# VectorE makes the first sequence's gate weights, in the fourth unit of a Mamba and expert-gate kernel

**Profiler page.** The page is one execution under the profiler, slowest core; times in us unless marked ns, Lnnn a source line. Parts: engine busy times, 40 slices in busy tenths (PEclk is TensorE's granted clock), DMA queues, the critical chain, the costliest instruction groups (busy, mean ns, idle before and its releaser), DMA issues.

```text
span 328.5 us, 4547 instructions; the slowest of 8 cores (325.3 to 328.5 us)
## 1 busy us (share of the span) xinstructions
PE 286.3 (87%) x1539; PEld 233.0 (71%) x1539; DVE 273.0 (83%) x330; ACT 225.9 (69%) x518; POOL 268.5 (82%) x174
## 2 busy tenths in 40 slices
PE   8899688599977889998779999698999889899895
PEld 7776427488764777875667887587878678687674
DVE  1488796989999999999969999999999878246573
ACT  5477649897787986959798577887388327445670
POOL 4691599999999999999999999999999909610263
PEclk9999959899998999999999999987999999999999
DMA  6974980303124042111304152130340000000100
GB/s 163 307 232 67 253 255 14 131 0 132 35 95 128 0 130 68 64 73 58 129 0 130 16 179 58 71 129 1 131 113 0 2 0 2 0 0 2 49 3 32
DMA packets 10194, 26.70 MB, mean 81 GB/s; under 512 B 1205, under 2 KB 3640, under 8 KB 10042
## 3 DMA queue, kind: packets, MB, share of 16 engines
q1 hardware_dynamic: 10166, 26.41, 26.4%
q10 hardware_dynamic: 4, 0.00, 0.0%
HBM read 25.75 MB, written 0.66 MB: 80 GB/s over the span
## 4 chain that ended last, share of the span: by engine, by line
DVE 25%; PE 23%; ACT 18%; POOL 17%; issue 13%; DMA 3%; DVEq 0%; POOLq 0%; ACTq 0%
DVE decay_ps L1505 11%; POOL h L596 10%; ACT decay_ps L851 7%; DVE h L1505 6%; POOL h L608 5%; PE decay_ps L1271 4%; PE work_ps L1187 3%; PE y_ps L1173 3%; DMA bc_all<-bc_scratch 2%; DVE xi L1489 2%; ACT L737 2%; PE decay_ps L1322 2%; PE work_ps L1233 2%; DVE h L1518 2%; ACT dt L822 1%
## 5 line engine op out<-in xcount | busy, mean ns | idle before, releaser
L596 POOL TENSOR_TENSOR h<-u,bc_all 128x1024 f32<-128x1024 f32 x63 | 147.5, 2361 | 11.3 <-DVE h L1718 10.8
L1173 PE MATMUL y_ps<-h,ident 128*128 128x256 f32 x512 | 124.8, 393 | 7.5 <-POOL h L608 4.8
L1173 PEld LDWEIGHTS y_ps<-h,ident 128*128 128x128 f32 x512 | 97.8, 197 | 23.3 <-POOL h L608 6.5
L851 ACT ACTIVATE decay_ps<-dt,neg_a 128x255 f32<-128x255 f32 x256 | 105.7, 459 | 3.0 <-DVE h L1505 3.0
L1505 DVE TENSOR_TENSOR_SCAN decay_ps<-decay_ps,h 128x1024 f32<-128x1024 f32 x36 | 82.2, 2282 | 4.0 <-ACT decay_ps L851 3.9
L1505 DVE TENSOR_TENSOR_SCAN h<-decay_ps,h 128x1024 f32<-128x1024 f32 x28 | 63.9, 2281 | 3.0 <-ACT decay_ps L851 2.9
L608 POOL TENSOR_TENSOR h<-h,bc_all 128x1024 f32<-128x1024 f32 x28 | 66.2, 2369 | 0.0
L1518 DVE TENSOR_TENSOR h<-decay_ps,bc_all 128x1024 f32<-128x1024 f32 x36 | 44.1, 1225 | 2.4
L640 POOL TENSOR_TENSOR h<-first_picked,h 128x512 bf16<-128x512 f32 x8 | 11.1, 1404 | 27.5 <-ACT h L913 27.5
L849 ACT ACTIVATE decay_ps<-zeros 128x4 f32<-128x4 f32 x40 | 6.9, 174 | 37.8 <-DVE h L1518 37.7
L1104 PE MATMUL work_ps<-h_t,in_w_sb 128*128 128x256 f32 x112 | 26.1, 382 | 3.0 <-ACT dt L822 1.7
(11 more groups left out here) (190 smaller groups left out, 380.0 us busy)
## 6 DMA issues: line engine op xcount, KB each, us to landing
bc_all<-bc_scratch SPq DMA_DIRECT2D x32, 512.0 KB, 4.5
in_w_sb<-in_w_dram SPq DMA_DIRECT2D x4, 512.0 KB, 12.2
h<-wmod_dram SPq DMA_DIRECT2D x1, 1024.0 KB, 14.3
out_w_sb<-out_w_dram SPq DMA_DIRECT2D x1, 1024.0 KB
xproj_sb<-xproj_dram SPq DMA_DIRECT2D x1, 640.0 KB, 11.7
x_buf<-x_dram SPq DMA_DIRECT2D x2, 256.0 KB, 6.8
h<-wmod_dram SPq DMA_DIRECT2D x1, 512.0 KB, 6.6
dt_w_sb<-dt_w_dram SPq DMA_DIRECT2D x1, 512.0 KB, 12.1
```

The source lines that it names most:

```text
L596: pool.tensor_tensor(states(s), u[d][:, j:j + 1, :].broadcast_to([P, SQ, T]), b_all[:, q % 2], ALU.mult).then_inc(w_done, 1)
L851: last = act.activation(decay_ps[:, k % 2, i, lo:hi], dt[d][:, j, lo:hi], ACT.Exp, scale=neg_a[:, d, j, SQ * q + i:SQ * q + i + 1])
L1173: last = pe.matmul(y_ps[:, j, :], ident[:], states(s)[:, i, :], start=False, stop=(q == NQ - 1 and i == SQ - 1), skip_group_check=True)
```

**Starting point.**

| | before |
|---|---|
| median of 3 runs | 330.69 us (330.3 to 333.61) |
| profiled execution, its own time | 330.32 us |
| its span, the slowest core | 328.5 us |
| VectorE (DVE) busy | 273.0 us, 83% |
| GpSimd (POOL) busy | 268.5 us, 82% |
| TensorE (PE) busy | 286.3 us, 87% |
| ScalarE (ACT) busy | 225.9 us, 69% |

**Reference program.**

```python
def step(h, inp):                                  # selective scan
    dt_t, B_t, C_t, x_t = inp
    h = jnp.exp(dt_t[..., None] * A) * h + (dt_t * x_t)[..., None] * B_t[:, None, :]
    y = jnp.einsum('bds,bs->bd', h, C_t)
    return (h, y)
...
y = _selective_scan(xi, dt, Bm, Cm, A, D) * jax.nn.silu(z)
r = fwd + jnp.flip(bwd, 1) + h                     # both directions, norm, projection
...
logits = jnp.clip(xt @ gate_w.T, -50.0, 50.0)
top_w, top_idx = jax.lax.top_k(logits, TOP_K)      # TOP_K = 2
rw = jax.nn.softmax(top_w, axis=-1)                # the gate weights
vals = jnp.einsum('tk,tks->ts', rw, weighted[top_idx])
contrib = jax.ops.segment_sum((xt[:, cols] * vals).T, rows, num_segments=H)
out = xt @ W.T + contrib.T
```

**Modification.**

`weigh_gates` of GpSimd goes away. VectorE calls its own `weigh_gates(0)` where it called `share_out(0)`, which that function holds, and this call moves from step 59 to step 62 (`share`, 27 to 30). `gates2` is no longer read.

```diff
-BACK_AT = dict(..., gates=22, gap=27, share=27, gates2=30, ..., turn_gate=31, copy_gate=39, value=32, product=33)
+BACK_AT = dict(..., gates=22, gap=27, share=30, gates2=30, ..., turn_gate=31, copy_gate=39, value=32, product=33)
...
-            def weigh_gates():
-
-                count = [0]
-
-                def after(ins):
-                    count[0] += 1
-                    ins.then_inc(gate_chain, 1)
-                    pool.wait_ge(gate_chain, count[0])
-
-                pool.wait_ge(share_made, 1)
-                after(pool.tensor_tensor(odds[:], odds[:], odds_left[:], ALU.subtract))
-                after(pool.tensor_tensor(gate[:, 0], odds[:], share[:, :, None].broadcast_to([P, TT, E]), ALU.mult))
-                for i in range(SPLIT):
-                    after(pool.tensor_copy(gate_part[:, i], gate[:, i % 2]))
-                    if i + 1 < SPLIT:
-                        after(pool.tensor_tensor(gate[:, (i + 1) % 2], gate[:, i % 2], gate_part[:, i], ALU.subtract))
-                for i in range(SPLIT):
-                    dst = parts_of(gates)[:, :, :, i, :]
-                    last = pool.tensor_copy(dst, gate_part[:, i, :, None, :].broadcast_to([P, TT, SPLIT, E]))
-                last.then_inc(gate_ready, 1)
-
...
-                if back_now(s, "gates2") == 0:
-                    weigh_gates()
...
                 if back_now(s, "share") == 0:
-                    share_out(0)
+                    weigh_gates(0)
```

More of the change, by code:

```diff
@@ L79 @@
 EXPERT_AT = dict(max=10, exp=12, scale=12, scaled=17, turn=18, copy=18, mix=(20, 22, 22, 23), weigh=25, part=(28, 34, 36), rest=(29, 35), turn_w=(38, 38, 39, 39), copy_w=(39, 40, 41, 41))
-BACK_AT = dict(join=(10, 10), stats=(11, 12), factors=(12, 13), norm=(13, 14), turn=(11, 13), affine=(14, 15), attention=(13, 14), residual=(15, 15), factors2=(17, 17), norm2=(18, 19), turn2=(17, 18), affine2=(18, 19), cut=19, rest=19, cut2=23, rest2=22, logits=(20, 20), gates=22, gap=27, share=27, gates2=30, pick=24, copy_pick=25, turn_gate=31, copy_gate=39, value=32, product=33)
+BACK_AT = dict(join=(10, 10), stats=(11, 12), factors=(12, 13), norm=(13, 14), turn=(11, 13), affine=(14, 15), attention=(13, 14), residual=(15, 15), factors2=(17, 17), norm2=(18, 19), turn2=(17, 18), affine2=(18, 19), cut=19, rest=19, cut2=23, rest2=22, logits=(20, 20), gates=22, gap=27, share=30, gates2=30, pick=24, copy_pick=25, turn_gate=31, copy_gate=39, value=32, product=33)
 BY_VECTOR = (21, 41, 45, 55)
```

**After the run.** Change in run time: +1.1%.

The changed kernel takes 333.81 us (median of 4 runs, 333.67 us the fastest) against 330.82 us for the kernel before (median of 4 runs). The ratio is 1.011, with a 95% interval of 1.0094 to 1.0127: it is slower by a little over 1%.

A forecast was written before the change was run, and what follows sets the result against it. TensorE, working in program order without a gap up to the last sum, was taken as the bound; gates delaying it 2.1 us move the end by about 2.1 us (0.6%), to 332.8 us, range 331.6 to 334.1 us.

The forecast's parts named there:

- TensorE is held at the transpose, and the sum of state 59 starts 2.1 us later: Fourth unit, step 63: gates come at about 260.0 us, so the sum starts at about 260.5 us, not 258.39 us.
- VectorE needs 2.1 us for the gates: Behind the C product of state 62: 2.1 us with the reciprocal, as for the second sequence; 0.1 us saved earlier.
- GpSimd's 2.5 us buy nothing: Fourth unit: GpSimd is relieved of 251.18 to 253.71 us, without gain, since the gates hold TensorE by then.
- The product of state 63 comes later but in time: End of the scans: scan 63 and its product come 2 us later; the last sum needs that product at about 269 us.
- The tail moves along as a whole: After the last sum, which releases the gating of y and the whole tail: the end moves by about 2.1 us.
- The idle stretch might cost TensorE some clock, half a microsecond or so: At the gate transpose: a wait of 3 us might cost half a microsecond or so of clock, allowed for in the range.
- The other side, 329.5 us without a wait at the gates: VectorE is earlier or the gates do not hold TensorE; the 1.15 us wait for GpSimd goes: about 329.5 us.

**Why the prediction was right in the mechanism and wrong in the size.**

The main cause, shown: VectorE comes to the gate weights behind the C product of state 62, TensorE stands at their transpose, which is ahead of the sum of state 59 in its program, and waits 3.3 us there. That costs 2.0 us on every core. Behind this wait the granted clock falls to one half on five of eight cores (six in a second execution), on three of these eleven while TensorE still stands idle and on eight 0.1 to 1.3 us after it has begun again, and that costs those cores 1.5 to 3.0 us more. The slowest core sets the time, and it was a core with a fall in both executions; the span grew by 3.4 us. With TensorE kept busy by 13 matmuls of zeros ahead of the transpose the clock stayed at full speed, all cores paid 2.0 us, and the kernel took 331.9 us (median), 1.8 us over the kernel before, where the changed kernel beside it took 333.4 us.

Point by point:

- *TensorE is held at the transpose, and the sum of state 59 starts 2.1 us later.* Right. Measured from the end of the C product of state 62, the sum starts 2.55 us behind it; the forecast had 2.53 us. The cost was 2.0 us on the three cores whose clock held, and on all eight with TensorE kept busy.
- *VectorE needs 2.1 us for the gates.* Right in the number, and in part by luck: 256.22 to 258.48 us, 2.26 us, a little more than the 2.1 us it took for the second sequence. GpSimd happened to end its product at 256.58 us, just ahead of VectorE's first TENSOR_SCALAR at 256.65 us. With the same work at step 59, beside a running GpSimd, three of these small instructions took 6.3 us more and the kernel took 338.3 us; the forecast had not asked what GpSimd runs meanwhile.
- *GpSimd's 2.5 us buy nothing.* Right: the product of state 59 was ready early, the 1.15 us wait for it vanished, and the wait for the gates covered it. GpSimd then stood idle for 4.17 us ahead of its last product.
- *The product of state 63 comes later but in time.* Right: in core 4 it ends at 260.75 + 2.35 = 263.1 us and its sum starts at 270.49 us.
- *The tail moves along as a whole.* Right: 60.2 us before and after.
- *The idle stretch might cost TensorE some clock, half a microsecond or so.* Here the prediction failed: this term was too small, and it stood in the range but not in the 332.8 us. It measured 1.5 to 1.7 us on nine of the eleven cores that had it and 3.0 us on the two on which the clock fell 0.8 to 0.9 us ahead of the transpose; and the metric takes the worst of eight cores. 2.0 us plus 1.5 us is over 1% of 330.7 us, and slower by over 1% had been given a chance of only 0.13. The trace of the kernel before had the price; it stands below this list.
- *The other side, 329.5 us without a wait at the gates.* Did not happen; with the transpose moved one step behind the sum of state 59 the best cores were still 1.0 us slower than before, since TensorE then waited 1.6 us at the transpose and 0.6 us at the matmuls that follow it.

The price of a fall, in core 6 of the kernel before, at 213 us: TensorE had waited 3.00 us for ScalarE ahead of another transpose. Its timeline, then its stretch, with the granted clock of 0.50 behind the five engines:

```profile
213.31 0.66 PE L1201 MATMUL work_ps<-ident,late 128*128 128x128 f32 x2 [3.00 <-ACT late L870]
213.76 3.12 PE L1173 MATMUL y_ps<-h,ident 128*128 128x256 f32 x8
...
214.00:216.00 2.00, 2.00 (x6) 1.55 (x6) 1.97 (x2) 2.00 (x6) 2.00 (x2) 0.50 0.00 0
```

The transpose took 0.66 us and not 0.41 us, the sum 3.12 us and not 1.89 us: 1.5 us for a fall. All eight cores waited 2.99 to 3.54 us there, and the clock fell on all eight. Of the five slices of the span before with a clock under 9 tenths, one (41 to 49 us) stands at 5, and not at 8 or 7 as the section on the profile before has it.

The Trainium skill, "TensorE: Matmul & The Clock Gate", section "What's actually happening", says that the array's clock has two states, 2.4 GHz when it has been busy and 1.2 GHz when it has been idle, and that the activity monitor runs free of the kernel, so that the moment of a change varies from run to run. The traces agree in both: from 255 to 265 us the clock was 1.00 or 0.50 on every core of the kernel before and of the changed kernel (a stretch between is a mean), and the changed kernel had the same wait of 3.31 us with the fall on core 5 and without it on core 1.

**What to carry to other kernels.**

Before work is moved to an engine with room, look up who takes its result next and what stands behind that consumer in its program: a small result that comes late to a transpose early in TensorE's order holds everything behind it, however much time the relieved engine gains. On many cores, count an idle stretch of TensorE at the price of the unlucky core: the fall came on five or six of eight cores, and in both profiled executions of the changed kernel the slowest core had it. And look in the trace at hand for an idle stretch of the same length, and at what it cost there. Small VectorE instructions among long GpSimd ones may cost a whole GpSimd instruction each, so place them where GpSimd has run dry.

**What the runs showed of the hardware.**

- With the gates on VectorE at step 59, a TENSOR_SCALAR of 128x8 took 2.3 us instead of 0.18 us and a cast of 128x16 2.27 us instead of 0.17 us, each ending with the GpSimd instruction that ran at the time. The Trainium skill, "SBUF — State Buffer", section "Who interferes with whom", says that VectorE and GpSimd share a port pair as an exclusive lock, that casts and tensor_scalar can be among the VectorE instructions that take it, and that the other engine then waits for the whole instruction. The trace agrees in that these two kinds stood behind GpSimd.
- The length of one wait alone does not say whether the clock falls. After a single wait of 3.3 us at the transpose of the gates it fell on eleven of sixteen cores, and in the kernel before after 2.99 to 3.54 us ahead of another transpose on eight of eight. With the transpose of the gates one step later it fell on five of eight cores after waits of 1.6 and 0.6 us with only that transpose between them. After a single wait of 1.56 us (GpSimd making the gates one step later, six cores) or 1.15 us (the kernel before, eight cores) it did not; but at 220 to 223 us of the kernel before, after eight matmuls of 8 columns and one wait of 1.4 to 1.5 us, it fell on six of seven cores. What decides it on a given core stays open.
- The fall often came when TensorE was already at work again: 0.1 to 1.3 us after the start of the transpose on eight of the eleven cores of the changed kernel.
- A fall was not undone by the first matmuls: on the slowest core of the changed kernel one sum of eight took 3.62 us and not 1.89 us, and the next, with the clock rising inside it, 2.55 us.
